# Reordering one step of a windowed attention: projection ahead of the transposes, exponentials in two halves, values' copy a step later, normalisers first

**Profiler page.** The page is one execution under the profiler, slowest core; times in us unless marked ns, Lnnn a source line. Parts: engine busy times, 40 slices in busy tenths (PEclk is TensorE's granted clock), DMA queues, the critical chain, the costliest instruction groups (busy, mean ns, idle before and its releaser), DMA issues. The chain is left out here.

```text
span 1049.9 us, 26317 instructions
## 1 busy us (share of the span) xinstructions
PE 960.8 (92%) x8445; PEld 848.0 (81%) x8445; DVE 760.4 (72%) x3038; ACT 618.7 (59%) x1915; POOL 418.6 (40%) x788
## 2 busy tenths in 40 slices
PE   5899999998999899989998999899989997899996
PEld 3578989797979798979797989797878886789895
DVE  5676676866686767676867687778676866688885
ACT  4265665665666566666666666666666666465653
POOL 3333343433343434343434343435343433153535
PEclk9899999999999999999999999999999998899999
DMA  9000000000000000000000000000000011010101
GB/s 330 11 2 6 2 3 2 3 2 4 2 3 2 4 2 3 2 4 2 2 2 5 2 3 2 4 2 3 2 4 2 2 46 47 1 40 20 40 20 41
DMA packets 15380, 17.71 MB, mean 17 GB/s; under 512 B 2892, under 2 KB 14181, under 8 KB 15256
## 3 DMA queue, kind: packets, MB, share of 16 engines
q1 hardware_dynamic: 14552, 13.88, 4.0%
q10 hardware_dynamic: 704, 2.17, 0.5%
HBM read 11.74 MB, written 4.19 MB: 15 GB/s over the span
## 5 line engine op out<-in xcount | busy, mean ns | idle before, releaser
L1224 POOL TENSOR_SCALAR s<-s,neg_em,inv 128x256 f32<-128x256 f32 x512 | 277.7, 557 | 0.1
L867 ACT ACTIVATE s<-s,neg_m 128x256 f32<-128x256 f32 x512 | 252.9, 502 | 0.0
L1221 POOL TENSOR_TENSOR r<-em,inv 128x12 f32<-128x12 f32 x128 | 26.7, 208 | 504.6 <-DVE inv L1055 504.6
L1038 DVE CUSTOM_DVE_ANT_0 s<-ps_s,masks 128x256 f32<-128x256 f32 x512 | 186.1, 420 | 0.5
L858 ACT ACTIVATE q_hi<-ps_proj,bias_col 128x256 fp32r<-128x256 f32 x129 | 61.1, 474 | 181.9 <-PE ps_proj L575 181.9
L1111 DVE COPY pt<-ps_row 128x512 f32<-128x512 f32 x128 | 88.5, 692 | 79.2 <-PE ps_row L615 78.6
L670 PE MATMUL ps_row<-pt,v 128*64 128x128 f32 (+1 forms) x1536 | 140.3, 318 | 4.7 <-DVE ot_lo L1114 4.7
L615 PE MATMUL ps_pt<-ident,s 128*128 128x128 f32 x512 | 84.0, 287 | 46.5 <-POOL s L1224 32.5
L997 DVE SCALAR_TENSOR_TENSOR q_lo<-ps_proj,bias_col,q_hi 128x256 fp32r<-128x256 f32 x129 | 62.4, 484 | 86.5 <-ACT key_hi L858 86.5
L670 PEld LDWEIGHTS ps_row<-pt,v 128*64 128x64 f32 x1536 | 91.0, 137 | 40.6 <-issue 6.3
L615 PEld LDWEIGHTS ps_pt<-ident,s 128*128 128x128 f32 x512 | 55.0, 142 | 68.2 <-POOL s L1224 45.3
(11 more groups left out here) (264 smaller groups left out, 2589.5 us busy)
## 6 DMA issues: line engine op xcount, KB each, us to landing
x_res<-in_x SPq DMA_DIRECT2D x8, 512.0 KB, 10.3
out<-f_y SPq DMA_DIRECT2D x16, 256.0 KB, 2.1
raw_k<-in_wk ACTq DMA_DIRECT2D x1, 1024.0 KB, 8.0
raw_v<-in_wv SPq DMA_DIRECT2D x1, 1024.0 KB, 9.9
raw_q<-in_wq ACTq DMA_DIRECT2D x1, 1024.0 KB, 11.5
raw_o<-in_wo SPq DMA_DIRECT2D x1, 1024.0 KB, 10.6
f_int_gate<-in_w_gate SPq DMA_DIRECT2D x1, 768.0 KB, 5.0
f_int_up<-in_w_up SPq DMA_DIRECT2D x1, 768.0 KB, 6.8
```

The source lines that it names most:

```text
L867: last = nc.scalar.activation(s[:, slot, u, :], s[:, slot, u, :], ACT.Exp, bias=neg_m[:, slot, u:u + 1], accum_out=total[:, slot, u:u + 1])
L1038: nc.vector.tensor_tensor_reduce(out=s[:, slot, u, :], in0=ps_s[h][:, tile * WIN:(tile + 1) * WIN], in1=masks[:, MASK_AT[2 * st.cp + tile] ...
L1224: last = nc.gpsimd.tensor_scalar(s[:, slot, u, :], s[:, slot, u, :], neg_em[:, slot, u:u + 1], inv[:, slot, u:u + 1], ALU.add, ALU.mult)
```

**Starting point.**

| | before |
|---|---|
| median of the timed runs | 1049.47 us (1049.46 to 1050.08) |
| the profiled execution | 1051.73 us, its span 1049.9 us |
| busy: PE, DVE, ACT, POOL | 960.8, 760.4, 618.7, 418.6 us |
| mean granted TensorE clock | 0.985 |
| 110 to 850 us (attention): PE, DVE, ACT, POOL busy | 691.06, 536.80, 454.23, 298.30 us of 740 |
| denominator (L1051), reciprocal (L1055), mean of one | 156 ns, 178 ns |

**Task.**

```python
def _L0_attn_ref(x, Wq, bq, Wk, bk, Wv, bv, Wo, bo):
    Q = (x @ Wq + bq).reshape(B, N, N_HEAD, Q_DIM).transpose(0, 2, 1, 3)
    K = (x @ Wk + bk).reshape(B, N, N_HEAD, Q_DIM).transpose(0, 2, 1, 3)
    V = (x @ Wv + bv).reshape(B, N, N_HEAD, V_DIM).transpose(0, 2, 1, 3)
    scores = jnp.einsum('bhid,bhjd->bhij', Q, K)
    ...
    columns = jnp.where(band[None, None], scores, jnp.float32(0.0))
    attn = jax.nn.softmax(columns, axis=-1)
    out = attn @ V
    out = out.transpose(0, 2, 1, 3).reshape(B, N, N_HEAD * V_DIM)
    return out @ Wo + bo
...
x = x + _layernorm(_L0_attn_ref(_layernorm(x, axis=-1), ...), axis=-1)
x = x + _layernorm(_L0_ffn_ref(_layernorm(x, axis=-1), ...), axis=-1)
```

**Patch.** On TensorE the projection of queries and keys stands in front of the transposes of the weights. On ScalarE the four exponentials of a step are two halves, the first in front of the evacuation of queries and keys and the second at the end of the step; the copy of the transposed weights moves behind that evacuation. On VectorE the normalisers are first in the step, ahead of the masks, the low part of the output stands ahead of the weights' copy, and the values are copied out of PSUM in the next step, in between. On GpSimd the power for the norm of y is taken one step earlier.

```diff
--- before.py
+++ after.py
@@ -778,11 +778,11 @@
                     output_projection(st)
                 if in_first(i) and kk == LAG:
                     pe.wait_ge(col_lo, 1)
+                if full:
+                    projections(st, True)
                 if reached(behind.k, 0) and (full or kk < LAG):
                     transpose_weights(behind)
-                if full:
-                    projections(st, True)
-                else:
+                if not full:
                     last_output_projection(kk)
                 if full and st.p in X_AT:
                     transpose_x(st.c + 1, X_AT.index(st.p))
@@ -861,9 +861,9 @@
                 at = pos(2 * cp + 1) * P
                 return to_hi(key["hi"][:, p, at:at + CHUNK], bank_now[:, CHUNK:2 * CHUNK], bk[:, p:p + 1])
 
-            def exponentials(st):
+            def exponentials(st, units):
                 slot = st.pos % SLOTS
-                for u in range(4):
+                for u in units:
                     last = nc.scalar.activation(s[:, slot, u, :], s[:, slot, u, :], ACT.Exp,
                                                 bias=neg_m[:, slot, u:u + 1], accum_out=total[:, slot, u:u + 1])
                 return last
@@ -872,11 +872,14 @@
                 act.wait_ge(misc_mm, misc_x(c, half))
                 nc.scalar.copy(xnt["hi"][:, cp, half, :], ps_misc[:, 0:XW]).then_inc(xnt_hi, 1)
 
-            def exponentials_of(masked_now):
+            def exponentials_of(masked_now, tile):
                 slot = masked_now.pos % SLOTS
-                act.wait_ge(neg_m_done, masked_now.k + 1)
-                nc.scalar.activation(em[:, slot, :], neg_m[:, slot, :], ACT.Exp).then_inc(em_done, 1)
-                exponentials(masked_now).then_inc(exp_done, 1)
+                if tile == 0:
+                    act.wait_ge(neg_m_done, masked_now.k + 1)
+                    nc.scalar.activation(em[:, slot, :], neg_m[:, slot, :], ACT.Exp).then_inc(em_done, 1)
+                last = exponentials(masked_now, range(2 * tile, 2 * tile + 2))
+                if tile == 1:
+                    last.then_inc(exp_done, 1)
 
             def step(i, kk, full=True):
                 st, masked_now, behind, out = Step(i, kk), Step(i, kk - 1), Step(i, kk - LAG), Step(i, kk - LAG - 1)
@@ -885,7 +888,8 @@
                 n = first_item(st.p)
                 early = full and st.p == WO_AT and reached(st.c, 1)
                 if early:
-                    exponentials_of(masked_now)
+                    exponentials_of(masked_now, 0)
+                    exponentials_of(masked_now, 1)
                     act.wait_ge(misc_mm, misc_wo(st.c))
                     if reached(st.c, 2):
                         act.wait_ge(x1_done, st.c - 1)
@@ -895,12 +899,8 @@
                     if out.p == 0 and reached(st.c, 1):
                         act.wait_ge(misc_mm, misc_wo(st.c))
                     nc.scalar.copy(ot["hi"][:, out.p, :], ps_o[:, 0:CHUNK]).then_inc(ot_hi, 1)
-                if late:
-
-                    act.wait_ge(pt_mm, 2 * behind.k + 1)
-                    if reached(behind.k, 1):
-                        act.wait_ge(pv_mm, behind.k)
-                    nc.scalar.copy(pt[:, 0, :], ps_pt[0][:, :]).then_inc(pt_a, 1)
+                if has_masked and not early:
+                    exponentials_of(masked_now, 0)
                 if full:
 
                     act.wait_ge(proj_mm, item_count(st.c, n))
@@ -909,13 +909,19 @@
                     p = (st.p + 1) % PAIRS
                     to_hi(q["hi"][:, (st.pos + 1) % 2, :], item_bank(n)[:, 0:CHUNK], bq[:, p:p + 1])
                     keys_hi(item_bank(n), p, st.cp if st.p < PAIRS - 1 else 1 - st.cp).then_inc(hi_done, 1)
+                if late:
+
+                    act.wait_ge(pt_mm, 2 * behind.k + 1)
+                    if reached(behind.k, 1):
+                        act.wait_ge(pv_mm, behind.k)
+                    nc.scalar.copy(pt[:, 0, :], ps_pt[0][:, :]).then_inc(pt_a, 1)
                 if full and st.p in X_AT:
                     x_hi(st.c + 1, 1 - st.cp, X_AT.index(st.p))
                 if full and st.p == RT_AT and reached(st.c, 1):
                     act.wait_ge(misc_mm, misc_rt(st.c))
                     nc.scalar.copy(rt[:, :], ps_misc[0:GR, 0:CHUNK]).then_inc(rt_hi, 1)
                 if has_masked and not early:
-                    exponentials_of(masked_now)
+                    exponentials_of(masked_now, 1)
                 if in_first(i) and kk == 0:
 
                     for b in range(BATCH):
@@ -1097,25 +1103,32 @@
                 if full and st.p == WO_AT:
                     dve.wait_ge(misc_mm, misc_x(st.c + 1, 1))
                     normalise_x(st.c + 2)
+                ready = Step(i, kk - 2)
+                if reached(ready.k, 0) and (full or kk < 2):
+                    normalisers(ready)
                 if reached(masked_now.k, 0) and (full or kk == 0):
                     if kk == 1:
                         dve.wait_ge(edge_first, 16 * (i + 1))
                     if kk == PAIRS + 1:
                         dve.wait_ge(edge_last, 16 * (i + 1))
                     mask(masked_now)
+                if reached(out.k, 0) and (full or kk <= LAG):
+                    dve.wait_ge(ot_hi, out.k + 1)
+                    nc.vector.tensor_tensor(ot["lo"][:, out.p, :], ps_o[:, 0:CHUNK],
+                                            ot["hi"][:, out.p, :].bitcast(F32), ALU.subtract).then_inc(ot_lo, 1)
+                if reached(masked_now.k, 0) and (full or kk == 0):
+                    n_, what = first_item(masked_now.p) + 1, ITEMS[masked_now.p][1]
+                    dve.wait_ge(proj_mm, item_count(masked_now.c, n_))
+                    if reached(masked_now.c, 1):
+
+                        dve.wait_ge(pv_mm, PAIRS * (masked_now.c - 1) + 2 * what[1] + 2)
+                    values_out(item_bank(n_), 2 * masked_now.cp + what[0], what[1])
                 if late:
 
                     dve.wait_ge(pt_mm, 2 * behind.k + 2)
                     if reached(behind.k, 1):
                         dve.wait_ge(pv_mm, behind.k)
                     nc.vector.tensor_copy(pt[:, 1, :], ps_pt[1][:, :]).then_inc(pt_b, 1)
-                if reached(out.k, 0) and (full or kk <= LAG):
-                    dve.wait_ge(ot_hi, out.k + 1)
-                    nc.vector.tensor_tensor(ot["lo"][:, out.p, :], ps_o[:, 0:CHUNK],
-                                            ot["hi"][:, out.p, :].bitcast(F32), ALU.subtract).then_inc(ot_lo, 1)
-                ready = Step(i, kk - 2)
-                if reached(ready.k, 0) and (full or kk < 2):
-                    normalisers(ready)
                 if full:
                     dve.wait_ge(hi_done, qk_count(st.k + 1))
                     p = (st.p + 1) % PAIRS
@@ -1126,13 +1139,6 @@
                         x_lo(st.c + 1, 1 - st.cp, X_AT.index(st.p))
                     if st.p == RT_AT and reached(st.c, 1):
                         rt_low(st.c, ps_misc)
-
-                    for m_, what in enumerate(ITEMS[st.p][1:], n + 1):
-                        dve.wait_ge(proj_mm, item_count(st.c, m_))
-                        if reached(st.c, 1):
-
-                            dve.wait_ge(pv_mm, PAIRS * (st.c - 1) + 2 * what[1] + 2)
-                        values_out(item_bank(m_), 2 * st.cp + what[0], what[1])
                     if in_first(i) and kk == 1:
                         dve.wait_ge(col_hi, 1)
                         nc.vector.tensor_tensor(xsum_cols["lo"], ps_col[:, 0:KE * BATCH], xsum_cols["hi"].bitcast(F32),
@@ -1238,7 +1244,7 @@
 
             def step(i, kk):
                 st = Step(i, kk)
-                if st.p == 6 and reached(st.c, 1):
+                if st.p == 5 and reached(st.c, 1):
                     y_power(st.c - 1)
                 scale_weights(st)
                 if st.p == 7 and reached(st.c, 1):
```

**Estimate beforehand.** TensorE bounds attention: 46.5 us a chunk, plus 5.1 for the ring, 0.7 y's statistics, 1.2 loop gap, less 2.9 slack, gives 50.6, 1.0 over now; times 16 is 16 us. Forecast 1065 us, 80% range 1032 to 1090.

**Effect.** Change in run time: +2.5%.

| | before | after |
|---|---|---|
| median of the timed runs | 1049.78 us (1049.46 to 1050.59) | 1075.71 us (1074.66 to 1077.35) |
| ratio to before | | 1.0247, 95% interval 1.023 to 1.0265 |
| span of the profiled execution | 1049.9 us | 1073.6 us |
| two chunks, one turn of the loop (y's copy to y's copy) | 102.57 us | 106.23 us |
| steps of a chunk without the turn, transposes to transposes | 49.97 us | 51.42 us |

The change costs 25.9 us in the medians and 23.7 us between the two profiled executions, which the rest of this paragraph takes apart. Two chunks with one turn of the loop take 3.66 us more in the pair of the table. Counted from a chunk's first transposes of weights, the six pairs with a turn take 2.1, 3.5, 3.8, 3.8, 3.7 and 3.9 us more.

What follows compares the result with a forecast made beforehand.

Steps and rivals of the forecast that it cites:

- the ring: Attention, VectorE and ScalarE: closed chain of waits turning in 5.7 us against TensorE's 5.0, about 5.1 us a chunk.
- one turn: Denominators 0.33, masks 1.71, exponentials 2.16, queries' and keys' evacuation 0.84, weights' copy 0.58, hops 0.1: 5.7 us.
- The part of the halves: ScalarE: evacuation of queries and keys (0.84 us) and weights' copy (0.58 us) stand between the exponentials' halves, lengthening the chain.
- The floor: TensorE in an attention chunk: about 46.5 us of pure work, a plain step needing about 5.0 us.
- the size now: Attention chunk in the kernel before: 49.6 us, from twenty steps that took 124 us.
- y's statistics: Work on VectorE for the norm of y, adding 0.7 us a chunk.
- the slack: Time in hand after the step with the output projection, taking off some 2.9 us a chunk, estimated as half a turn.
- The turn of the loop: VectorE's gap when the hardware loop turns, adding 1.2 us a chunk.
- The best case: Projection ahead of the transposes hides nearly all their 32.5 us wait for GpSimd, normalisers first helping: about 1017 us.

**Why the prediction was right, and which of its terms were off.**

**What the prediction was.** It said that the kernel would be slower, 1065 us against 1049.5, with a range of 1032 to 1090, because the new orders of VectorE and ScalarE close a ring that turns in 5.7 us where TensorE needs about 5.0 us for a step. Measured were 1075.7 against 1049.8 us.

**The main cause, shown.** The change put VectorE's normalisers (the denominators of the softmax and their reciprocals) in front of its masks. The denominators of a step need that step's last exponential, so the next masks now wait for it, and through the masks so do the next exponentials, the evacuation and the copies on which TensorE depends. With the normalisers alone moved back behind the masks and the copy of the weights, and everything else of the change kept, the kernel took 1034.2 us instead of 1075.7. Given the rest of the change, that single placement costs 41.5 us and turns a gain of 15 us into a loss of 26 us.

**The ring, step by step.** The prediction added up one turn (denominators, masks, exponentials, evacuation, weights' copy) to 5.7 us, and the sum is right: in the trace after, it takes 5.74 us from the last exponential's sum to the next step's. Some of that is luck, as two of its terms are off in opposite directions. From the start of the masks to the start of the first small exponential 1.98 us pass, not 1.71; the exponentials, evacuation and weights' copy take 3.38 us, not 3.58, as they overlap a little. The first has a reason that the prediction did not have: the small operation that negates the maxima takes 364 ns on average instead of 171:

```profile
L1043 DVE TENSOR_SCALAR neg_m<-m 128x4 f32<-128x4 f32 x128 | 21.8, 171 | 4.4
...
L1049 DVE TENSOR_SCALAR neg_m<-m 128x4 f32<-128x4 f32 x128 | 46.6, 364 | 4.4
```

After, GpSimd is scaling weights when it starts in 127 of 128 steps; before, in none. The two go together; no run separates them.

That the ring is a closed chain, and not just two busy engines, is shown by a pair of runs: two small copies added to ScalarE between the halves of the exponentials, 0.18 us a step, made the kernel 19.4 us slower (0.18 x 7 x 16 = 20.2), and the same copies at the start of ScalarE's step, ahead of its waits, changed nothing (1075.4 us).

**The part of the halves.** The prediction made the split of the exponentials around the evacuation a link of the ring. It is one as the kernel stands, but not a necessary one. With ScalarE's whole order of before put back the kernel still took 1070.6 us, and the denominators' wait for the last exponential rose from 23.7 to 54.8 us. The chain then closes over two steps through TensorE's transposes and the values' copy, by the timeline. Both ways pass through denominators and masks.

**What the wait shown on TensorE is not.** The trace after puts TensorE's longest new wait down to the copy of the values, which the change moved a step later. It is where the ring touches TensorE, not its cause: with that copy alone put back the kernel took 1084.7 us, and TensorE waited 53.8 us for ScalarE's copy of the weights.

**The floor and the size now: mis-sized.** The sum took 46.5 us of pure work for a chunk and 49.6 us as its present time, from one stretch of twenty steps in 124 us. That stretch held two output projections and one turn of the loop, where two and a half chunks have 2.5 and 1.25. A chunk of before takes 51.3 us (102.57 us for two, one turn of the loop among them), and with the ring open (the normalisers moved back) the steps of a chunk without that turn still add up to 48.3 us, an undisturbed step taking 5.13 us and not the 5.0 of the sum. What the prediction put on top of the floor for the ring, y's statistics and the slack, 5.1 + 0.7 - 2.9 = 2.9 us a chunk, is 51.42 - 48.26 = 3.2 us in the steps: nearly right. The difference of two chunks was forecast as 2.0 us and came out as 3.66 us: both figures, for the floor and for the present time, were nearly 2 us a chunk too low, and that they cancelled for the most part is luck. Of the 3.66 us, 1.45 us lie in the chunk without the turn and 2.2 us in the one with it. The steps of one chunk (from one step's transposes to the next one's, from the step with the output projection on) were, in us, 5.01, 5.09, 5.09, 6.30, 6.84, 5.43, 5.31, 10.90 before and 5.13, 5.12, 5.39, 6.05, 5.77, 6.07, 6.07, 11.82 after. The slack carries two steps, then the ring's pace shows, and even the long step, whose projection gives everyone time, is 0.9 us longer, for it starts late.

**The turn of the loop: priced, with too little.** VectorE's gap at a turn of the hardware loop, whose body holds two chunks, was put at 1.2 us a chunk. After, its rows of "issue" (time in which it waited for nothing that the profile shows) hold 9.2 and 12.8 us over six turns, 3.7 us a turn, or 1.8 us a chunk, where before they held 12.6 us over five, 2.5 us. After, and then before:

```profile
DVE denom L1057 <- issue: 12.8, 6, 2.2
...
DVE neg_em L1055 <- issue: 9.2, 6, 1.7
...
DVE y_small L993 <- issue: 12.6, 5, 2.7
```

TensorE's granted clock fell from full (2.4 GHz) to half (1.2 GHz) for 3.4 us behind the turn in four of six turns after and in two of six before. In one such stretch after, 577.5 to 581.4 us, it was 0.56 on average, and the same TensorE work took 3.9 us that takes 2.3 us a step later at full clock. TensorE had stood still for 2.54 us until 576.0 us. "TensorE: Matmul & The Clock Gate" of the Trainium skill, in its part on the clock gate, has the array at half rate when it has been idle; the rows agree in four turns, while behind two others, with stands of 3.0 and 2.6 us, the clock stayed full. The falls explain next to nothing of the 25.9 us: after, the chunks with a turn took 54.9, 54.9, 55.1 and 55.1 us where the clock fell and 54.9 and 55.0 us where it did not, which fits a pace that the ring sets and not TensorE.

**The best case: too high.** The prediction gave up to 32 us for the projection in front of the transposes, the whole of their wait for GpSimd. TensorE's edit alone, in the kernel before, removed 31 us of that wait and gave 11.5 us (1039.4 against 1050.9 on the same chip). With the ring open but the rest of the change in place it was 15. The prediction also wanted the normalisers first for this gain; they were not needed, as in the kernel with them moved back the transposes waited 1.4 us in all for GpSimd:

```profile
PE ps_pt L615 <- POOL s L1230: 1.4, 2, 0.7
```

In that kernel the step behind y's norm takes 5.45 us, where it took 6.84 us before and with TensorE's edit alone. VectorE's wait of 30.2 us for GpSimd's power is gone there too, which the change takes a step earlier; no run shows the worth of that edit by itself. A wait that goes is only worth what the next constraint leaves of it.

**Why the first blocker found misleads.** "Perfetto Trace Analysis" of the Trainium skill, in its section on performance opportunities, advises to find the gaps on the most-contended engine and what blocks it. Here that names the values' copy, which was not the cause; one had to follow the chain on until it came back to itself. The same section warns that TensorE's matmul busy share is a poor measure of how close a kernel is to roofline. The traces agree: the share is 92% before and after while the kernel lost 2.5%, and the busy time rose from 960.8 to 989.3 us for the same 8445 matmuls.

**What to carry to other kernels.**

Where engines run in order, look at each reordering for a closed chain through two steps: add up one turn of it, and compare it with what the bounding engine needs for a step. A small operation that waits for the very last result of another engine (here the denominators, 0.3 us of work) should not stand in front of the work which that engine needs next, unless the turn is still shorter than the step. To tell a ring from mere load, add the same small work once inside the chain and once in a wait: only inside does the end time move.

**What the runs showed of the hardware that was not expected.**

At the turn of the hardware loop, whose body holds 16 steps, VectorE and TensorE stood for 2 to 4 us with nothing awaited that the profile shows. The gap's length is not constant. It is 2.5 us a turn for VectorE before, 3.7 us after, and 3.9 us with the normalisers moved back (23.4 us over six turns). The instruction queue that fetched 45 packets (0.37 MB) before fetched 81 (0.66 MB) after, though only 112 instructions more were executed. The packets do not set the gap: with ScalarE's order of before in the kernel after, the queue fetched 52, and VectorE's gap was 3.7 us a turn all the same (22.0 us over six turns). "Advanced Engine Details and Errata" of the Trainium skill, in its section on the ISA cache, states a cache of two lines of 256 instructions for engines other than TensorE. VectorE executes 158 instructions a chunk here, 316 in a body, its waits and register work not counted; no run here varied the length of the body, and the cause of the longer gap stays open.
